# A fused wavelet, attention and feed-forward kernel: second bias on another engine, first loads and engine orders rewritten

## The chip, the core and the metric

The kernel runs on one core of one Trainium2 chip. The metric is the device time of one execution in microseconds (us). Before the change the median of three runs is 270.11 us (268.86 to 271.05).

## What is computed

The input x is 32 batches of 375 tokens of 256 numbers. A layer with two levels of a wavelet low pass (8 taps, stride 2), attention with one head, and a feed-forward part whose GELU is piecewise linear on fixed-point values. All of it is float32.

```python
y = jnp.swapaxes(x, 1, 2)
for _ in range(2):
    y = _afb1d_low(y, h0)              # 8 taps, stride 2: 375 -> 191 -> 99 tokens
h = jnp.swapaxes(y, 1, 2)
# attention on the normalized h
qkv = einsum('bnd,ed->bne', _layernorm(h), W_qkv)
h = h + softmax(q * D**-0.5 @ k.T) @ v
# feed-forward: float2fix rounds to multiples of 2**-8
u = float2fix(einsum('bsd,df->bsf', _layernorm(h), w1) + b1, 8)
u = float2fix(interp(u, 33 breakpoints of gelu on [-4, 4]), 8)
out = h + float2fix(einsum('bsf,fd->bsd', u, w2) + b2, 8)
```

## The kernel before

**Tiling.** The 32 batches are eight groups of four. Each batch's 99 tokens are kept as four blocks of 25, so a group has 400 columns (COLS). The 256 features are two chunks of 128 (d), the 1024 hidden ones eight chunks (c). Both levels of the low pass are one matrix, built at the start from the taps; TensorE applies it to x in `low_pass`. Products that need more than one pass of precision take each operand as a high part and a remainder (`_h`, `_l`): `three_pass` issues three matmuls per product.

**Stages of a group.** `low_pass` (psA), normalization, `transposes` (psB), `values`, `queries`, `scores`, `softmax`, `transpose_p`, `attend` (psA), `residual`, second normalization, `transposes(…, 1, psC)`, eight `up_chunk` (psH, two banks in turn), each followed by `quantize` on ScalarE with the first bias; then per half of four chunks on ScalarE and VectorE `segments`, `rests`, `gelu_here`, `gelu_next`, `slopes`, `rises`, `lines`, `unquantize`; then `down` (psB), `round_out`, `transpose_out` and `finish`, and the store.

**The second bias.** `down(e, d, q)` adds eight products for one half q of the hidden chunks and one half d of the features. After the last one a further matmul (L1254) adds b2, which lies as two rows in `b2_parts`, times `ones`. `round_out` on ScalarE then adds the constant ROUND_Q (a float32 number so large that the sum is rounded to a multiple of 1/256), into `rounded_t`, and `finish` on VectorE subtracts it again and adds the residual.

**Order.** Nothing schedules this kernel: for each engine the order is written out by hand in three functions. `opening` does group 0 in two halves (`half_…`) and leads groups 1 and 2 in; `iteration(k)`, for k = 1 to 5, does the feed-forward of group k, the attention of f = k + 1, the low pass of n = k + 2 and the end of e = k - 1; `closing` finishes groups 5 to 7. Engines wait on semaphores for one another. `pe.wait_ge(q_ready, …)` ahead of `transposes(n, 0, psB)` protects psB until both `round_out` of e have read it. `keep_busy` issues matmuls whose result nobody reads.

**Loads.** SyncE loads x of a group as four DMAs, one per block, into the one buffer `xs`; group 0 comes in two halves of two batches. The loads of the first half, of two thirds of W_qkv, of the second half, of the last third and of w1 wait for one another's landing. The load of group 1 waits for both low passes of group 0 (conv_done).

**The size test.** `column_norms` on TensorE and `size_up` on VectorE work out a bound on the hidden values from w1 and b1; `activation_size` and `sized` read its result (`large`) into registers. With this data the branches on it (`pe.If`, `dve.If`) are not taken.

## Time and profile before

| | before |
|---|---|
| median of three runs | 270.11 us |
| the profiled execution | 269.81 us |
| its span | 268.0 us |
| TensorE matmuls (PE) | 248.4 us busy, 93%, 1533 |
| VectorE (DVE) | 213.4 us busy, 80%, 364 |
| ScalarE (ACT) | 209.3 us busy, 78%, 307 |
| GpSimd (POOL) | 41.3 us busy, 15%, 68 |
| moved by DMA | 21.63 MB |
| mean granted TensorE clock | 0.986 |

The span is the time from the first to the last instruction of the profiled execution; some 1.8 us lie around it. PE is the matmul side of TensorE, PEld its weight loads, SP SyncE. Matmuls overlap, so the duration of one is longer than its share of the time. A granted clock of 1.00 is 2.4 GHz, of 0.50 it is 1.2 GHz. The chain of waits is followed back from the last instruction, at each step to what released it.

### The profile page before, as it was taken

The page shows a single profiled execution, that of the slowest core. Times are in us where ns is not written, and L with a number is a line of the kernel's source. Part 1 is how long each engine was busy: PE and PEld are TensorE (multiplying, and loading weights), DVE is VectorE, ACT ScalarE, POOL GpSimd, SP SyncE. Part 2 cuts the span into 40 slices and gives each one's busy share as a digit, 9 for nine tenths or more (in the row PEclk, how much of TensorE's full clock was granted, in tenths as well). Part 3 has the DMA queues.
Part 4 walks back from the last instruction along what each step waited for, and adds up shares of the span by engine and source line. Part 5 has one row for each costly group of instructions (what it writes and reads, how often), then busy time and mean ns, then how long its engine had stood idle before and what let it go on. Part 6 is the DMA issues. An engine that isn't in the chain of part 4 may idle for free.

```text
span 268.0 us, 4286 instructions
## 1 busy us (share of the span) xinstructions
PE 248.4 (93%) x1533; PEld 222.6 (83%) x1533; DVE 213.4 (80%) x364; ACT 209.3 (78%) x307; POOL 41.3 (15%) x68
## 2 busy tenths in 40 slices
PE   5899769989999999999999999999999999999781
PEld 5566339978889997999799979999799998988780
DVE  6535785388999969998699959996899798999932
ACT  1147588896899869986999699988998898788530
POOL 5040312020006000420024002400060004000000
PEclk9599999999999999999999999999999999999999
DMA  5889738100063023601190018101000200002012
GB/s 144 246 274 311 205 106 253 35 0 2 0 196 90 1 61 100 187 4 49 25 272 2 14 50 263 23 0 61 4 0 4 61 0 2 0 0 63 0 47 74
DMA packets 21530, 21.63 MB, mean 81 GB/s; under 512 B 1038, under 2 KB 21252, under 8 KB 21509
## 3 DMA queue, kind: packets, MB, share of 16 engines
q1 hardware_dynamic: 21274, 21.24, 27.9%
q8 instruction: 13, 0.21, 0.3%
q10 hardware_dynamic: 235, 0.11, 0.2%
q14 instruction: 8, 0.07, 0.1%
HBM read 18.10 MB, written 3.24 MB: 80 GB/s over the span
## 4 chain that ended last, share of the span: by engine, by line
PE 74%; DVE 10%; ACT 8%; issue 3%; DMA 1%; POOLq 1%; POOL 0%; DVEq 0%; ACTq 0%
PE psH L1161 20%; PE psB L1246 13%; PE psB L1161 7%; PE psC L1161 6%; PE psC L1215 5%; PE psA L1182 4%; PE psA L1229 4%; PE psC L1191 2%; PE psB L1191 2%; ACT gl_h L414 2%; PE psA L1261 2%; DVE g L956 1%; DVE seg L963 1%; PE psC L1222 1%; ACT kq L501 1%
## 5 line engine op out<-in xcount | busy, mean ns | idle before, releaser
L1246 PE MATMUL psB<-gl_h,w_h 128*128 128x400 f32 x128 | 45.8, 358 | 2.7 <-ACT gl_h L414 2.7
L1161 PE MATMUL psH<-x_h,w_h 128*128 128x400 f32 x128 | 46.5, 364 | 1.6 <-ACT kq L501 1.5
L1161 PE MATMUL psH<-x_h,w_l 128*128 128x400 f32 x128 | 44.1, 344 | 0.0
L1246 PE MATMUL psB<-gl_h,w_l 128*128 128x400 f32 x128 | 44.0, 344 | 0.0
L1161 PE MATMUL psH<-x_l,w_h 128*128 128x400 f32 x128 | 43.9, 343 | 0.0
L501 ACT ACTIVATE kq<-psH,b_q 128x400 int32<-128x400 f32 x64 | 37.3, 594 | 4.4 <-PE psH L1161 3.1
L367 POOL TENSOR_TENSOR vareps<-moments,eps 128x4 f32<-128x4 f32 x14 | 11.6, 831 | 161.6 <-DVE moments L887 161.6
L1161 PEld LDWEIGHTS psH<-x_h,w_h 128*128 128x128 f32 x128 | 24.0, 188 | 7.9 <-issue 5.0
L956 DVE SCALAR_TENSOR_TENSOR g<-kq,g 128x1600 f32<-128x1600 int32 x16 | 29.2, 1825 | 0.5
L963 DVE SCALAR_TENSOR_TENSOR seg<-g 128x1600 int32<-128x1600 f32 x16 | 29.0, 1814 | 0.1
L949 DVE TENSOR_TENSOR g<-g 128x1600 f32<-128x1600 f32 x16 | 29.0, 1811 | 0.0
L414 ACT ACTIVATE gl_h<-seg 128x1600 fp32r<-128x1600 int32 x16 | 24.7, 1546 | 3.4 <-DVE seg L963 3.4
L1246 PEld LDWEIGHTS psB<-gl_h,w_h 128*128 128x128 f32 x128 | 24.1, 188 | 3.7 <-ACT gl_h L414 1.8
L516 ACT ACTIVATE g<-seg,next_seg 128x1600 f32<-128x1600 int32 x16 | 25.9, 1619 | 0.0
L509 ACT ACTIVATE g<-seg 128x1600 f32<-128x1600 int32 x16 | 24.7, 1542 | 1.1 <-DVE seg L937 1.1
L1246 PEld LDWEIGHTS psB<-gl_h,w_l 128*128 128x128 f32 x128 | 24.1, 188 | 0.1
L1161 PEld LDWEIGHTS psH<-x_l,w_h 128*128 128x128 f32 x128 | 24.1, 188 | 0.0
L1161 PEld LDWEIGHTS psH<-x_h,w_l 128*128 128x128 f32 x128 | 24.0, 188 | 0.0
L937 DVE TENSOR_SCALAR seg<-kq 128x1600 int32<-128x1600 int32 x16 | 15.9, 994 | 5.4 <-ACT kq L501 5.4
L373 POOL TENSOR_TENSOR rstd<-vareps,minus_half 128x4 f32<-128x4 f32 x14 | 18.7, 1334 | 0.6
L414 ACT ACTIVATE t<-psC 128x800 f32<-128x800 f32 (+1 forms) x9 | 7.2, 797 | 12.2 <-PE psC L1161 10.9
L1161 PE MATMUL psB<-wv_h,x_h 128*100 128x256 f32 x56 | 16.2, 289 | 0.0
(154 smaller groups left out, 524.2 us busy)
## 6 DMA issues: line engine op xcount, KB each, us to landing
xs<-in_x SPq DMA_DIRECT2D x14, 512.0 KB, 5.7
xs<-in_x SPq DMA_DIRECT2D x7, 448.0 KB, 4.1
xs<-in_x SPq DMA_DIRECT2D x7, 384.0 KB, 7.4
out<-h SPq DMA_DIRECT2D x21, 100.0 KB
g<-in_L_ffn_w SPq DMA_DIRECT2D x2, 1024.0 KB, 7.5
xs<-in_x SPq DMA_DIRECT2D x4, 256.0 KB, 4.6
out<-h SPq DMA_DIRECT2D x7, 96.0 KB
seg<-in_L_attn_W_qkv SPq DMA_DIRECT2D x1, 512.0 KB, 3.8
```

The lines of the kernel that those rows point to most:

```text
L373: nc.gpsimd.tensor_tensor(rstd[:, n, :], vareps[:, n, :], minus_half[:, :], ALU.pow).then_inc(rstd_ready[n], 1)
L414: return nc.scalar.activation(dst, src, ACT.Copy, scale=scale)
L501: nc.scalar.activation(kq[:, q, c % HALF, :], psH[:, c % 2, 0:COLS], ACT.Identity, bias=b1_q[:, c:c + 1], scale=QUANT).then_inc(k_ready, 1)
L509: nc.scalar.activation(g0[:, half, chunks, :], seg[:, half, chunks, :], ACT.Gelu, scale=1.0 / QUANT)
L516: nc.scalar.activation(g1[:, half, chunks, :], seg[:, half, chunks, :], ACT.Gelu, bias=next_seg[:, 0:1], scale=1.0 / QUANT).then_inc(gelu_ ...
L937: nc.vector.tensor_scalar(seg[:, half, chunks, :], kq[:, half, chunks, :], -SEG, None, ALU.bitwise_and).then_inc(seg_ready, 1)
L949: nc.vector.tensor_tensor(g1[:, half, chunks, :], g1[:, half, chunks, :], g0[:, half, chunks, :], ALU.subtract).then_inc(slope_done, 1)
L956: nc.vector.scalar_tensor_tensor(out=g1[:, half, chunks, :], in0=kq[:, half, chunks, :], scalar=QUANT / SEG, in1=g1[:, half, chunks, :], o ...
L963: nc.vector.scalar_tensor_tensor(out=seg[:, half, chunks, :], in0=g0[:, half, chunks, :], scalar=QUANT, in1=g1[:, half, chunks, :], op0=AL ...
L1161: last = nc.tensor.matmul(dst, lhs(a, c), rhs(b, c), start=(n == 0), stop=(n == len(terms) - 1))
L1215: last = nc.tensor.matmul(psC[:, 0, b * P:b * P + PACK], t[:, c, b * P:(b + 1) * P], x1[:, c, b * PACK:(b + 1) * PACK], start=(c == 0), st ...
L1246: nc.tensor.matmul(dst, w[:, c, d * P:(d + 1) * P], gl_h[:, c, :], start=(c == 0 and w is w2_h), stop=False)
```

## The change

- The bias matmul goes. b2 is loaded as two more rows beneath b1 (`b_s`), transposed with it, and copied to `b2_q`, one number per feature. `round_out` moves from ScalarE to VectorE and adds b2 and ROUND_Q in one instruction. In `down`, the last product comes behind the branch.
- SyncE's first loads no longer wait for one another. x of group 1 is loaded in two halves, each after the low pass of the same half of group 0, ahead of w1; it was one load behind w1.
- The taps are loaded by ScalarE's queue: the half of them that each half of the partitions needs straight to its rows (`own_taps`), and all of them to `taps`. Two copies, four products and a memset on VectorE become one comparison and one product of 532 columns; GpSimd masks the rows without a tap.
- `qkv_high` and `qkv_low`, which counted both weights in order, become separate semaphores, so that the order of the two is free.
- The orders of all engines are rewritten. In `opening`, the second half goes ahead of the first from the attention on; `size_up` and `column_norms` go to the end of the opening; `half_values(0)` goes behind the second half's. In `iteration`, TensorE has one `up_chunk` ahead of `queries` and two more by `scores`, `down(e, 0, 0)` ahead of `low_pass`, and `transpose_out(e)` ahead of `up_chunk(k, 7)`. In `closing`, the last transposes use other PSUM tiles (psC and psH), and `finish` of groups 5 and 6 goes behind the last `lines`.

**SyncE, from its first instruction** (`seg` and `g` hold the raw weights). Before:

```order
L292 DMA taps<-in_L_tok_h 128x8
L296 DMA xs<-in_x 112x2x256
L296 DMA xs<-in_x 128x2x256 x2
L296 DMA xs<-in_x 96x2x256
L302 DMA seg<-in_L_attn_W_qkv 128x4x256
L296 DMA xs<-in_x 112x2x256
L296 DMA xs<-in_x 128x2x256 x2
L296 DMA xs<-in_x 96x2x256
L306 DMA seg<-in_L_attn_W_qkv 128x2x256
L308 DMA g<-in_L_ffn_w 128x2x1024
L276 DMA xs<-in_x 112x4x256
```

After:

```order
L294 DMA xs<-in_x 112x2x256
L294 DMA xs<-in_x 128x2x256 x2
L294 DMA xs<-in_x 96x2x256
L299 DMA seg<-in_L_attn_W_qkv 128x4x256
L294 DMA xs<-in_x 112x2x256
L294 DMA xs<-in_x 128x2x256 x2
L294 DMA xs<-in_x 96x2x256
L301 DMA seg<-in_L_attn_W_qkv 128x2x256
L305 DMA xs<-in_x 112x2x256
L305 DMA xs<-in_x 128x2x256 x2
L305 DMA xs<-in_x 96x2x256
L305 DMA xs<-in_x 112x2x256
```

The taps are gone from this queue; between the third piece of W_qkv (128x2x256) and w1 (128x2x1024) there are now the two halves of group 1.

**VectorE in one pass of the loop**, around the residual of group f, `h<-psA,rinv,y` (the BN rows ahead of it belong to group n, those behind it to group f; `seg<-kq` is `segments`, `kq<-kq` is `rests`). Before:

```order
L937 TENSOR_SCALAR seg<-kq 128x1600
L881 BN_STATS stats<-y 128x6 x4
L887 BN_AGGR moments<-stats 128x2 x4
L927 SCALAR_TENSOR_TENSOR h<-psA,rinv,y 128x256 x4
L970 COMPARE_AND_BRANCH
L972 SCALAR_TENSOR_TENSOR gl_l<-seg,gl_h 128x1600
L970 UNCONDITIONAL_BRANCH
L881 BN_STATS stats<-h 128x6 x4
L887 BN_AGGR moments<-stats 128x2 x4
L949 TENSOR_TENSOR g<-g 128x1600
L943 TENSOR_SCALAR kq<-kq 128x1600
L956 SCALAR_TENSOR_TENSOR g<-kq,g 128x1600
```

After:

```order
L862 BN_STATS stats<-y 128x6 x4
L868 BN_AGGR moments<-stats 128x2 x4
L918 TENSOR_SCALAR seg<-kq 128x1600
L908 SCALAR_TENSOR_TENSOR h<-psA,rinv,y 128x256 x4
L951 COMPARE_AND_BRANCH
L953 SCALAR_TENSOR_TENSOR gl_l<-seg,gl_h 128x1600
L951 UNCONDITIONAL_BRANCH
L962 TENSOR_SCALAR rounded_t<-psB,b_q 128x16x25
L862 BN_STATS stats<-h 128x6 x4
L868 BN_AGGR moments<-stats 128x2 x4
L924 TENSOR_SCALAR kq<-kq 128x1600
L962 TENSOR_SCALAR rounded_t<-psB,b_q 128x16x25
```

The statistics of group n are now ahead of the segments, one rounding (`rounded_t<-psB,b_q`) stands ahead of the statistics of group f and the other behind `rests`. The subtraction `g<-g`, the product `g<-kq,g` and so on follow below.

**VectorE at the end of the opening**, from the residual of group 1 (`h<-psA,rinv,y`) to the split of its second normalized tokens. Before:

```order
L927 SCALAR_TENSOR_TENSOR h<-psA,rinv,y 128x256 x4
L881 BN_STATS stats<-h 128x6 x4
L887 BN_AGGR moments<-stats 128x2 x4
L943 TENSOR_SCALAR kq<-kq 128x1600
L776 TENSOR_TENSOR x_l<-x,x_h 128x800
L894 TENSOR_SCALAR xn<-h,moments,rstd 128x256 x4
L937 TENSOR_SCALAR seg<-kq 128x1600
L776 TENSOR_TENSOR x_l<-psC,x_h 128x800
L949 TENSOR_TENSOR g<-g 128x1600
```

After:

```order
L908 SCALAR_TENSOR_TENSOR h<-psA,rinv,y 128x256 x4
L862 BN_STATS stats<-h 128x6 x4
L868 BN_AGGR moments<-stats 128x2 x4
L918 TENSOR_SCALAR seg<-kq 128x1600
L841 TENSOR_REDUCE bound<-psB 1x1
L842 TENSOR_SCALAR bound<-bound 1x1
L845 TENSOR_SCALAR bound<-bound 1x1
L848 TENSOR_SCALAR large<-bound 1x1
L855 TENSOR_LOAD large
L855 ISA x2
L875 TENSOR_SCALAR xn<-h,moments,rstd 128x256 x4
L763 TENSOR_TENSOR x_l<-x,x_h 128x800
```

The four rows that write `bound` and `large` and the load of the register, which stood far up in the opening, are now ahead of the normalization of group 1 (`xn<-h,moments,rstd`).

The diff, cut to its core:

```diff
             load_half(0)
-            sp.wait_ge(x_lead[0], 16 * BLOCKS // 2)
             sp.dma_start(wqkv_raw[:, 0:2 * DC, :], wqkv_v[:, 0:2 * DC, :]).then_inc(qkv_in, 16)
-            sp.wait_ge(x_rest[0], 16 * BLOCKS // 2)
             load_half(1)
-            sp.wait_ge(qkv_in, 16)
             sp.dma_start(wqkv_raw[:, 2 * DC:3 * DC, :], wqkv_v[:, 2 * DC:3 * DC, :]).then_inc(wv_in, 16)
-            sp.wait_ge(x_lead[1], 16 * BLOCKS // 2)
+            for i in range(2):
+                sp.wait_ge(conv_half[i], 1)
+                for j in range(BLOCKS):
+                    sp.dma_start(xs[0:x_rows[j], j, batches(i), :],
+                                 x_v[1, x_row[j]:x_row[j] + x_rows[j], batches(i), :]).then_inc(x_second[i], 16)
             sp.dma_start(w1_raw, w1.rearrange("(c p) f -> p c f", p=P)).then_inc(w1_in, 16)
-            load(Group(1))
             sp.dma_start(w2_raw, w2.rearrange("(c p) d -> p c d", p=P)).then_inc(w2_in, 16)
...
             def opening():
                 g1, g2 = Group(1), Group(2)
                 half_inverse_std(0, 0)
-                qk_high()
-                wv_high()
                 half_inverse_std(0, 1)
-                half_inverse_std(1, 0)
+                copy_wv_high()
+                copy_qk_high()
                 inverse_std(g1, 0)
                 half_inverse_std(1, 1)
+                half_inverse_std(1, 0)
                 inverse_std(g2, 0)
                 inverse_std(g1, 1)
...
-            act.dma_start(b1_s[:, :], b1.rearrange("(c p) -> c p", p=P)).then_inc(small_in, 16)
+            for side in range(2):
+                act.dma_start(own_taps[side * SIDE:(side + 1) * SIDE, :],
+                              h0[side * OWN:(side + 1) * OWN].partition_broadcast(SIDE)).then_inc(h0_in, 16)
+            act.dma_start(taps[:, :], h0.partition_broadcast(P)).then_inc(h0_in, 16)
+            act.dma_start(b_s[0:FC, :], b1.rearrange("(c p) -> c p", p=P)).then_inc(small_in, 16)
+            act.dma_start(b_s[FC:FC + DC, :], b2.rearrange("(c p) -> c p", p=P)).then_inc(small_in, 16)
...
-            for k in range(OWN):
-                last = nc.vector.tensor_scalar(first_placed[:, k, :], column_of, number_of[:, k:k + 1],
-                                               own_taps[:, k:k + 1], ALU.is_equal, ALU.mult)
...
+            nc.vector.tensor_tensor(first_placed, first_placed, own_taps.unsqueeze(2).broadcast_to(by_column),
+                                    ALU.mult).then_inc(band_steps, 1)
...
             def closing():
                 g5, g6, g7 = Group(NG - 3), Group(NG - 2), Group(NG - 1)
+                copy_v(g7)
+                copy_t(g7)
                 unquantize(g5, 0)
-                copy_t(g7)
-                copy_v(g7)
                 quantize(g6, 0)
                 softmax(g7)
...
+            def round_out(e, d):
+                dve.wait_ge(fo_done, DC * e.n + d + 1)
+                after(dve, ot_done, e.n)
+                nc.vector.tensor_scalar(rounded_t[:, d, :].rearrange("p (k l) -> p k l", l=LANE)[:, :, 0:BLOCK],
+                                        psB[:, d, 0:COLS].rearrange("p (k l) -> p k l", l=BLOCK), b2_q[:, d:d + 1],
+                                        ROUND_Q, ALU.add, ALU.add).then_inc(q_ready, 1)
...
                 moments_of(f, 1, h1[:, f.ring, :, :], h1_ready)
+                rests(k, 0)
+                round_out(e, 1)
                 slopes(k, 0)
-                rests(k, 0)
-                rises(k, 0)
                 normalize(f)
                 split_x1(n)
+                finish(e)
                 segments(k, 1)
                 split_x2(f)
+                rises(k, 0)
                 lines(k, 0)
-                finish(e)
...
+                lines(g7, 0)
+                round_out(g6, 0)
+                rests(g7, 1)
+                round_out(g6, 1)
+                slopes(g7, 1)
+                remainders(g7, 0)
+                rises(g7, 1)
+                lines(g7, 1)
                 finish(g5)
...
+                finish(g6)
                 remainders(g7, 1)
-                finish(g6)
+                round_out(g7, 0)
+                round_out(g7, 1)
...
                 if stop == FC:
-                    nc.tensor.matmul(dst, b2_parts[:, d * P:(d + 1) * P], ones[:, :],
-                                     start=False, stop=True).then_inc(fo_done, 1)
+                    last.then_inc(fo_done, 1)
...
                 pe.wait_ge(ones_made, 1)
-                keep_busy(psC[:, 0, 0:COLS], 13)
+                keep_busy(psC[:, 0, 0:COLS], 18)
                 lowpass_matrix()
-                transposed_b1()
+                keep_busy(psA[:, 0:2, :].rearrange("p b d -> p (b d)")[:, 0:COLS], 3)
                 half_low_pass(0)
-                pe.wait_ge(lowpass_made, 1)
-                keep_busy(psC[:, 0, 0:COLS], 2)
+                keep_busy(psH[:, 1, 0:COLS], 3)
                 product_qk()
...
-                column_norms()
-                pe.wait_ge(pt_half[0], 1)
-                half_transposes(1, 0, psC)
-                pe.wait_ge(bound_done, 2)
                 transposes(g1, 0, psB)
-                pe.wait_ge(pt_half[1], 1)
-                half_transposes(1, 1, psC)
                 pe.wait_ge(h1_half[0], 1)
                 pe.wait_ge(h1_half[1], 1)
                 low_pass(g2)
+                pe.wait_ge(pt_half[1], 1)
+                half_transposes(1, 1, psC)
+                pe.wait_ge(pt_half[0], 1)
+                half_transposes(1, 0, psC)
...
                 up_chunk(g0, 5)
+                pe.wait_ge(x1_ready, 3)
+                column_norms()
                 pe.wait_ge(k_ready, FC * 0 + 5)
                 up_chunk(g0, 6)
...
                 pe.wait_ge(x1_ready, k.n + 2)
                 values(f)
-                pe.wait_ge(x2l_ready, k.n + 1)
-                queries(f)
                 pe.wait_ge(k_ready, FC * (k.n - 1) + 7)
                 up_chunk(k, 0)
+                queries(f)
                 pe.wait_ge(k_ready, FC * (k.n - 1) + 8)
                 up_chunk(k, 1)
+                pe.wait_ge(k_ready, FC * k.n + 1)
+                up_chunk(k, 2)
                 pe.wait_ge(t_ready, k.n + 2)
                 scores(f)
...
                 pe.wait_ge(y_ready, k.n + 3)
                 attend(f)
+                down(e, 0, 1)
                 down(e, 1, 0)
-                down(e, 0, 1)
                 down(e, 1, 1)
-                pe.wait_ge(k_ready, FC * k.n + 3)
-                up_chunk(k, 4)
                 pe.wait_ge(k_ready, FC * k.n + 4)
                 up_chunk(k, 5)
                 pe.wait_ge(q_ready, DC * (k.n - 1) + 1)
```

## Rows read from the trace of the kernel before

**Rows 1.** Windows: stretch, its length, busy us of each engine, granted clock, DMA share, GB/s.

```profile
7.50:14.00 6.50, 6.24 (x23) 3.96 (x24) 3.23 (x12) 1.03 (x5) 0.91 (x2) 0.52 1.00 265
14.00:26.00 12.00, 11.49 (x70) 8.61 (x68) 5.78 (x16) 7.25 (x15) 2.53 (x4) 0.97 0.97 294
26.00:38.00 12.00, 8.18 (x51) 4.48 (x50) 9.01 (x31) 8.70 (x16) 3.55 (x8) 1.00 0.70 197
38.00:62.60 24.60, 23.00 (x150) 19.80 (x149) 16.03 (x37) 19.41 (x32) 3.37 (x6) 1.00 0.28 78
148.50:177.10 28.60, 28.60 (x189) 26.60 (x188) 24.65 (x40) 25.69 (x39) 4.83 (x6) 1.00 0.28 82
240.00:257.60 17.60, 14.88 (x85) 13.96 (x82) 16.05 (x12) 12.20 (x12) 0.00 (x0) 1.00 0.08 24
```

**Rows 2.** Chain of waits, loop: start us, us, engine and line, count.

```profile
111.20 0.18 PE psB L1254
...
148.54 2.81 PE psB L1161 x24
...
168.49 1.45 PE psB L1246 x8
170.12 2.17 PE psH L1161 x12
172.30 0.87 PE psB L1191 x8
```

**Rows 3.** Groups by form, ScalarE and VectorE: count, busy us, mean ns, idle before.

```profile
L529 ACT ACTIVATE rounded_t<-psB,round_q 128x400 f32<-128x400 f32 x16 | 9.6, 600 | 4.9 <-PE psB L1254 4.9
...
L776 DVE TENSOR_TENSOR x_l<-psC,x_h 128x400 fp32r<-128x400 f32 x2 | 1.1, 568 | 0.0
```

**Rows 4.** Timelines of VectorE and of GpSimd (POOL) in one pass.

```profile
151.22 1.22 DVE L980 SCALAR_TENSOR_TENSOR h<-psA,h 128x1024 f32<-128x1024 f32 x1
...
165.49 1.66 DVE L927 SCALAR_TENSOR_TENSOR h<-psA,rinv,y 128x256 f32<-128x256 f32 x4
167.19 1.40 DVE L881 BATCH_NORM_STATS2 stats<-h 128x6 f32<-128x256 f32 x4
...
170.73 0.99 DVE L943 TENSOR_SCALAR kq<-kq 128x1600 int32<-128x1600 int32 x1
...
165.47 0.20 POOL L367 TENSOR_TENSOR vareps<-moments,eps 128x4 f32<-128x4 f32 x1 [21.44 <-DVE moments L887]
...
169.18 1.69 POOL L367 TENSOR_TENSOR vareps<-moments,eps 128x4 f32<-128x4 f32 x1 [2.06 <-DVE moments L887]
```

**Rows 5.** Timeline of the start, TensorE: fillers and low-pass matrix.

```profile
1.34 4.01 PE L1114 MATMUL psC<-ones 128*128 128x400 f32 x13 [1.34 <-DVE ones L722]
...
7.51 1.08 PE L1119 MATMUL psC<-y 120*112 120x32 f32 x6 [2.16 <-DVE y L765]
```

**Rows 6.** Chain of waits, opening: taps, four low passes, start of the loop.

```profile
0.74 2.90 DMA taps<-in_L_tok_h
...
9.04 1.93 PE psA L1281 x8
...
15.07 1.04 PE psA L1281 x8
...
26.27 1.90 PE psH L1171 x16
...
38.38 1.85 PE psA L1182 x16
...
62.61 3.05 PE psB L1161 x24
```

**Rows 7.** Timelines of the opening: column norms and two normalizations.

```profile
33.02 1.08 PE L1153 MATMUL psB<-gl_l,column 128*2 128x512 f32 x4 [0.89 <-ACT gl_l L581]
...
36.91 0.73 DVE L794 TENSOR_SCALAR xn<-h,moments,rstd 128x256 f32<-128x256 f32 x2 [0.96 <-DVE large L868]
...
60.08 1.38 DVE L894 TENSOR_SCALAR xn<-h,moments,rstd 128x256 f32<-128x256 f32 x4
```

354 lines of the change are left out of this document (170 added, 184 removed).

## Prediction

> **What bounds the kernel now.** I read four views in this order: busy time by stretch, the chain of waits, the timelines of the opening, and the groups by form. The windows [rows 1] show three regimes. In one pass of the loop (148.5 to 177.1 us) TensorE is busy for all of its 28.60 us while VectorE works 24.65 and ScalarE 25.69: TensorE sets the pace, the other two have 3 to 4 us to spare. In 26 to 38 us TensorE is busy only 8.18 of 12 us: there the opening is a relay in which one engine waits for the next. In 7.5 to 14 us the granted clock is 0.52, so TensorE runs mostly at 1.2 GHz, and the DMA engines are fully used from there to 26 us (265 to 294 GB/s). The chain of waits [rows 2] confirms the loop: from 148.54, where a pass starts, its pieces are matmuls only. So time is to be had in three places: TensorE instructions in the loop, the relay before it (the loop starts at 62.61 [rows 6]), and the tail.
>
> **Second bias.** 16 bias matmuls go (two per group). Matmuls are pipelined; on the chain one of these costs 0.18 us, as its neighbours do (1.45 for eight) [rows 2]. The five passes lose 10 of them: 5 x 0.36 = -1.8 us. Two of the closing's six lie between the last product and the last rounding: -0.4 us. In exchange 16 roundings (600 ns each on ScalarE [rows 3]) go to VectorE. No row has that form there; below, a VectorE read of 400 psC columns takes 568 ns [rows 3], above, I take ScalarE's 600, so it is 0.5 to 0.6 us. VectorE's pass grows to about 25.8 us of 28.2, so it fits as a sum; the place is what matters.
>
> **The place of the roundings.** In a pass TensorE waits for both of them (q_ready) before the transposes of group k+2. The pieces ahead of those transposes are the same set as before without two bias matmuls, so TensorE is there 172.30 - 148.54 - 0.36 = 23.40 us into a pass [rows 2]. From the end of attend to there it has three blocks of down (1.45 each, and 0.1 between blocks) and one up_chunk (half of 2.17): 5.5 us [rows 2]. VectorE, in its new order, starts from the same end of attend: 0.1 us to see it, residual 1.66, rounding 0.52, statistics and aggregates 1.9 (from 167.19 until GpSimd can start on them, 169.18), rests 0.9 of its 0.99, rounding 0.6 [rows 3, 4]: 5.7 us. So TensorE waits about 0.2 us per pass, +1.0 us in five. The first pass starts with VectorE behind, since the new opening puts the bound on the weights (below) ahead of eight steps of group 0 and 1. Its idle time per pass, 28.60 - 24.65 = 3.95 us [rows 1], covers most of that; I take +0.3, between 0 and 1.
>
> **The start.** The taps are in after 2.90 us, at 3.64 [rows 6]. Now three small DMAs on ScalarE's queue replace the one on SyncE's, issued one after another beside the loads of x, and the last must land. Below, nothing is lost (3.64); above, they land with the first half of x (0.95 MB at 265 GB/s [rows 1], 3.6 us, so 7.3). I take 4.5, nearer to the row of a DMA that is as small. VectorE's steps behind them shrink: no copies, and one product of 532 columns instead of four of 133. From the taps to the matrix it took 3.9 us (3.64 to 7.51 [rows 5, 6]); I take 2.5, estimated from one step of 532 columns at the 568 ns of 400 [rows 3] and the small ones that stay, so the low-pass matrix starts at 7.0 instead of 7.51.
>
> **The clock.** Thirteen fillers take 4.01 us from 1.34; then TensorE idles 2.16 us, and in the next stretch the granted clock is 0.52 and the first half's low pass takes 1.93 us, where the same eight matmuls take 1.04 later [rows 1, 5, 6]. Eighteen fillers end near 6.3, leaving 0.7 us, with more fillers in the next gaps; I expect 2.4 GHz to hold. It is worth 0.9 us in the low pass and as much in the product of weights behind it, but the DMAs hide most. The Trainium skill (TensorE: Matmul & The Clock Gate, section What's actually happening) says that the half-rate clock is the default and that activity lifts it; here a trace row agrees, 0.52 behind an idle gap.
>
> **The loads.** SyncE waited for landings between its first loads; now it issues them back to back, so half 1 of x (0.95 MB behind 0.95 + 0.52 MB) lands near 12 us instead of after 14. Low pass of half 1: 15.07 before [rows 6], 12.0 now, -3 us. On GpSimd its inverse deviation no longer stands behind the cast of the value weights, and half_values(0) no longer stands ahead on TensorE: another us. So the low pass of group 1 runs at about 22 instead of 26.27 [rows 6]; its x, in two pieces ahead of w1, is in by then (4.6 MB from 3 us, about 19). The relay then runs as before with two halves reversed, 4 to 5 us earlier. Next comes low_pass(g2), 38.38 before [rows 6], so 33 or 34 by the relay. The wait of those transposes for the size test (bound_done) is gone too, at most the 2.8 us from norms to normalization [rows 7], so 32 to 33. Its load is queued behind w1 and w2: 6.7 + 1.9 MB from 3 us at 294 GB/s [rows 1] is in at 32.3. Both meet; I take 32.3, -6.0 us. ScalarE's and VectorE's splits of w1 and w2 are hidden by that wait and by values(g1).
>
> **What is given back.** From low_pass(g2) to the loop TensorE needed 62.61 - 38.38 = 24.2 us [rows 6], 1.6 of them idle in the stretch of 38 to 62.6 [rows 1]. Now two things come behind it that stood ahead: both half transposes (0.9, as eight in one piece [rows 2]) and column_norms (1.1 [rows 7]). And the bound on the weights is now worked out on VectorE just ahead of normalize(g1). The next normalization started 2.8 us behind the end of column_norms (33.02 + 1.08 to 36.91), and from a normalization's start to the end of its transposes 2.5 (60.08 to 62.61) [rows 7]: 5.3 us, over which TensorE has only chunks 6 and 7 and the transposes, 3.1 us. A new wait of 2.2 us replaces the old idle. 24.2 - 1.6 + 0.9 + 1.1 + 2.2, less 0.4 for two fillers that go, is 26.4, so the loop starts at 32.3 + 26.4 = 58.7: **-3.9 us**. Bounds: -2.5 (x in late, start late) to -5.5 (no wait at the norms).
>
> **The closing.** VectorE is its bound: 16.05 of 17.60 us busy [rows 1]. It gains four roundings (+2.1) before the last lines and sheds finish(g5) (-1.2, as long as the row of 151.22 [rows 4]) and about 0.6 of what it idles; ScalarE's softmax of group 7 stands behind one more unquantize (+0.3). With -0.4 from above: **+0.2**, bounds -0.5 and +1.0.
>
> **Sum.** -3.9 + 0.3 - 1.8 + 1.0 + 0.2 = -4.2 us. The profiled execution took 269.81 us (span 268.0), so 265.6 and a span of 263.8; against the median of 270.11, 0.3 above it, **265.9 us**.
>
> **Rivals.** (1) *The start slips.* The taps land with the first half of x at 7.3, or the clock falls anyway. The low pass starts 2 to 2.5 us later, and so does the first piece of group 1, leaving the queue idle. The relay loses about 2: 267.9. For it: no small DMA beside a large one is timed in this trace; against: 2.9 us for the taps. (2) *The opening's gain is spent before the loop*, because ScalarE's strict order (squares, copies, normalize) holds TensorE for 2 us more between queries and scores: 267.9. Against: TensorE is busy for 23.00 of the 24.60 us there [rows 1], and little of the old order made it wait. (3) *GpSimd is held off by VectorE.* Its first instruction of an inverse deviation took 1.69 us beside a VectorE subtraction and 0.20 alone [rows 4]. Now rests and slopes run as it wants to start; if each holds it, normalize(f) starts 1.1 us later, the split of x1 reaches TensorE 0.3 us late, and five passes cost +1.5: 267.4. The Trainium skill (SBUF — State Buffer, section SBUF: two separate sides) says that these two engines share a port pair and that the loser blocks for the whole instruction; the trace agrees as far as those two rows go. (4) *Slower: VectorE becomes the loop's bound.* Its 5.7 us against TensorE's 5.5 leave nothing: every microsecond by which residual or roundings are dearer is one per pass. From 0.8 us more per pass there is no gain; if each rounding holds 1.2 us (strided write from PSUM), five passes give +6.5 and the time is 272.4. For it: the form is unseen; against: no VectorE row of 400 columns exceeds 0.6.
>
> **Chances.** Forecast 0.50 (264.0 to 267.4), rival 1 0.17, rival 2 0.10, rival 3 0.08, rival 4 0.10, and 0.05 for 263 or below, where the wait at the norms vanishes too. A measurement tells about 1% (2.7 us, 267.4) from no change. Faster by more: the forecast, the lowest case, half of rival 3 and a third of rival 1, 0.65. Within 1%: the rest of those two and rival 2, 0.25. Slower: 0.10. The range of 8 in 10 reaches from 262.8 to 269.0; it leaves out rival 4, the tails of rivals 1 and 2 and part of the lowest case.
>
> **What would show it.** Right: loop from about 59 us; passes of 28.3 to 28.5 us; PEclk at 1.00 in 7 to 14 us; low_pass(g2) waiting for x near 32; a TensorE wait of about 2 us on xn before the first pass; roundings of 0.5 to 0.6 us. Wrong: taps after 5 us, passes above 28.6 with TensorE waiting on rounded_t, or a last VectorE line over 1 us later from the loop's end than before.

## The result and the profile after

The changed kernel is slower: 278.01 us (median of four runs, 277.88 to 278.36) against 269.95 us (four runs, 268.86 to 271.05), a ratio of 1.030 with an interval of 1.026 to 1.034. The profiled execution has a span of 276.2 us instead of 268.0.

| | before | after |
|---|---|---|
| TensorE matmuls (PE) | 248.4 us, 1533 | 252.1 us, 1537 |
| VectorE (DVE) | 213.4 us | 219.4 us |
| ScalarE (ACT) | 209.3 us | 201.8 us |
| mean granted clock | 0.986 | 0.973 |

Windows of the changed kernel (columns as in [rows 1]):

```profile
7.50:14.00 6.50, 2.50 (x13) 2.03 (x17) 2.35 (x11) 0.36 (x3) 0.00 (x0) 0.58 1.05 252
14.00:26.00 12.00, 11.19 (x68) 7.78 (x68) 4.56 (x14) 3.97 (x9) 2.99 (x6) 0.94 0.72 207
26.00:38.00 12.00, 10.09 (x58) 6.34 (x56) 7.25 (x21) 7.80 (x19) 2.84 (x4) 1.00 0.88 281
38.00:45.00 7.00, 6.01 (x38) 3.42 (x39) 4.73 (x12) 4.75 (x7) 1.82 (x4) 0.76 0.18 33
...
98.00:127.00 29.00, 28.81 (x190) 26.50 (x189) 25.89 (x44) 25.03 (x37) 4.03 (x6) 1.00 0.30 82
```

Where [rows 1] has TensorE busy for 6.24 of 6.50 us, it now works 2.50 and waits. The granted clock is low there as before (0.58, before 0.52), and once more in 38 to 45 us, where it was 1.00. In the loop TensorE is idle 0.19 us per pass.

Chain of waits of the changed kernel, opening (start us, us, what), answering to [rows 6]:

```profile
1.98 7.08 DMA taps<-in_L_tok_h
...
11.51 1.33 PE psC L1116 x6
...
14.00 1.71 PE psA L1283 x8
...
18.17 1.04 PE psA L1283 x8
...
38.99 1.67 PE psB L1188 x8
40.66 2.94 PE psA L1179 x16
...
68.37 3.04 PE psB L1158 x24
```

Two rows of the timeline of TensorE (in brackets the idle time ahead and what ended it), the low-pass matrix and the last transposes before the loop:

```profile
11.51 1.33 PE L1116 MATMUL psC<-y 120*112 120x32 f32 x6 [4.89 <-DVE y L754]
...
67.17 1.09 PE L1188 MATMUL psC<-ident,xn 128*128 128x128 f32 x8 [2.34 <-DVE xn L875]
```

The taps are in at 9.06 us; they were in at 3.64. The low pass of half 1 comes at 18.17 (15.07), low_pass(g2) at 40.66 (38.38), the loop at 68.37 (62.61).

Chain of waits at the end, changed kernel and then the kernel before, from the last lines(7,1):

```profile
260.73 1.84 DVE seg L944
...
262.59 1.55 ACT gl_h L415
...
264.18 4.77 PE psB L1244 x16
...
268.97 0.65 DVE rounded_t L962
...
270.42 0.69 DVE h L978
```

```profile
254.17 1.83 DVE seg L963
...
257.61 1.72 PE psB L1246 x8
...
259.52 1.45 PE psB L1246 x8
...
262.55 0.69 DVE h L989
```

The last 16 products take 4.77 us; before, they took 3.56 with two bias matmuls (257.61 to 261.17).

| stretch | before | after | difference |
|---|---|---|---|
| start to low pass of half 1 | 15.07 | 18.17 | +3.1 |
| to transposes(g1) | 20.76 | 20.82 | +0.1 |
| to low_pass(g2) | 2.55 | 1.67 | -0.9 |
| to the loop | 24.23 | 27.71 | +3.5 |
| five passes | 143.04 | 143.14 | +0.1 |
| last pass to the end of the span | 62.35 | 64.69 | +2.3 |

So the loss has three places: the start, the stretch from low_pass(g2) to the loop, and the closing. None is the loop. What in it is cause and what is echo, the chain alone does not tell; the runs below exchange single parts between the two kernels. Every chain and window is of one profiled execution; each ratio is to the kernel before, run beside it, with its interval.

### The profile page after: what moved, and what is told of

The parts are those of the page before. It is cut to its first block, busy times and chain, and to the rows that moved or that the text cites. A ratio compares the mean times of both kernels' runs of the same rounds, so it can differ in the third digit from the quotient of the medians.

```text
span 276.2 us, 4296 instructions
## 1 busy us (share of the span) xinstructions
PE 252.1 (91%) x1537; PEld 224.2 (81%) x1537; DVE 219.4 (79%) x371; ACT 201.8 (73%) x292; POOL 39.7 (14%) x68
## 4 chain that ended last, share of the span: by engine, by line
PE 56%; DVE 24%; issue 6%; ACT 4%; POOL 3%; DMA 3%; POOLq 1%; DVEq 1%; ACTq 0%
PE psH L1158 16%; PE psB L1158 6%; PE psC L1158 5%; PE psA L1179 4%; DVE stats L862 4%; PE psB L1244 4%; PE psC L1212 4%; PE psA L1226 4%; PE psB L1188 3%; DVE rounded_t L962 3%; DVE h L908 3%; DMA taps<-in_L_tok_h 3%; DVE kq L924 2%; DVE seg L944 2%; DVE g L930 2%
## 5 line engine op out<-in xcount | busy, mean ns | idle before, releaser
L1244 PE MATMUL psB<-gl_h,w_h 128*128 128x400 f32 x128 | 47.0, 367 | 2.5 <-ACT gl_h L415 2.5
L1244 PE MATMUL psB<-gl_h,w_l 128*128 128x400 f32 x128 | 45.0, 352 | 0.0
L368 POOL TENSOR_TENSOR vareps<-moments,eps 128x4 f32<-128x4 f32 x14 | 12.4, 888 | 173.0 <-DVE moments L868 173.0
L1244 PEld LDWEIGHTS psB<-gl_h,w_h 128*128 128x128 f32 x128 | 24.8, 194 | 3.3 <-ACT gl_h L415 2.5
L1244 PEld LDWEIGHTS psB<-gl_h,w_l 128*128 128x128 f32 x128 | 24.8, 194 | 0.2
L908 DVE SCALAR_TENSOR_TENSOR h<-psA,rinv,y 128x256 f32<-128x256 f32 x28 | 11.6, 477 | 7.1 <-PE psA L1226 4.2
L1158 PE MATMUL psB<-wv_h,x_l 128*100 128x256 f32 x56 | 15.7, 280 | 0.0
```

Source lines behind the costliest of these rows:

```text
L368: nc.gpsimd.tensor_tensor(vareps[:, n, :], moments[:, n, :, 1], eps[:, :], ALU.add).then_inc(vareps_done[n], 1)
L908: last = nc.vector.scalar_tensor_tensor(out=h1[:, f.ring, b, :], in0=psA[:, b, :], scalar=rinv[:, b:b + 1], in1=y[:, f.par, b, :], op0=ALU ...
L1158: last = nc.tensor.matmul(dst, lhs(a, c), rhs(b, c), start=(n == 0), stop=(n == len(terms) - 1))
L1244: return nc.tensor.matmul(dst, w[:, c, d * P:(d + 1) * P], gl_h[:, c, :], start=((c, w) == (0, w2_h)), stop=((c, w) == (FC - 1, w2_l)))
```

## The start: taps, clock and loads

**e1: taps at the head of SyncE's queue** (the changed kernel otherwise).

```diff
-            for side in range(2):
-                act.dma_start(own_taps[side * SIDE:(side + 1) * SIDE, :],
...
-            act.dma_start(taps[:, :], h0.partition_broadcast(P)).then_inc(h0_in, 16)
...
+            for side in range(2):
+                sp.dma_start(own_taps[side * SIDE:(side + 1) * SIDE, :],
...
+            sp.dma_start(taps[:, :], h0.partition_broadcast(P)).then_inc(h0_in, 16)
             wqkv_v = w_qkv.rearrange("(c p) d -> p c d", p=P)
             load_half(0)
```

> The three small loads of the taps moved from ScalarE's queue to the head of SyncE's, ahead of x; nothing else changed against the changed kernel (278.01 us). Theory A, the taps are late (9.06 us) because they share the DMA engines with the loads of x that were issued before them: now they land by 4.5 us, the low-pass matrix starts by 7.5 instead of 11.51, the clock does not fall, the loop starts 3 to 5 us earlier than 68.37, and the time is 273 to 275 us. Theory B, three broadcasts of so small pieces take 7 us wherever they stand: they land at 7 or later, x behind them, and the time is 278 us or more.

275.31 us (272.77 to 277.99), ratio 1.017 (1.010 to 1.024). Windows and, below, chain of waits of that run:

```profile
7.50:14.00 6.50, 5.14 (x28) 3.15 (x28) 2.06 (x11) 1.30 (x5) 0.91 (x2) 1.00 1.08 274
```

```profile
6.67 8.67 DMA xs<-in_x
...
15.48 1.10 PE psA L1283 x8
...
37.91 3.06 PE psA L1179 x16
...
65.75 3.04 PE psB L1158 x24
```

The clock stays up in 7.5 to 14 us, and the loop starts 2.6 us earlier. What then holds the low pass of half 1 is its x, which lands at 15.34; the last of its DMAs was issued only at 6.16 to 6.63, behind three DMAs of taps. In e8, with the same start, that x is in at 14.49.

**e2: x waits for the taps** (the taps on ScalarE's queue, as in the change).

```diff
+            sp.wait_ge(h0_in, 48)
             wqkv_v = w_qkv.rearrange("(c p) d -> p c d", p=P)
             load_half(0)
```

> The changed kernel, but SyncE issues its first load of x only when the taps have landed. Theory A: the taps, alone on the DMA engines, land 2.9 us behind their last issue (1.98), at 4.9 us; x follows 3 us later than it could, the low pass of the first half starts near 9.5 instead of 14.0, and the time is 274 to 276 us. Theory B: the taps still land at about 9 us, x lands at 13, and the time is 281 us or more.

278.93 us, 1.034 (1.029 to 1.040). The same three DMAs on the same queue, alone (chain of waits):

```profile
1.98 2.87 DMA taps<-in_L_tok_h
...
8.90 8.81 DMA xs<-in_x
```

They land 2.87 us after the issue instead of 7.08. So the lateness is contention with SyncE's loads, shown. The edit holds back W_qkv together with x, so it does not say which of the two it is. Other kernels with the start of the change have the same: 6.18 in e12, 6.20 in e15, 7.39 in e3. Holding x back only passes the lateness on to x (17.71).

**e12: the new start under the old orders**, that is taps, band, loads without waits and x of group 1 ahead of w1 of the change, in the kernel before.

```diff
-            sp.wait_ge(x_lead[1], 16 * BLOCKS // 2)
+            for i in range(2):
+                sp.wait_ge(conv_half[i], 1)
...
             sp.dma_start(w1_raw, w1.rearrange("(c p) f -> p c f", p=P)).then_inc(w1_in, 16)
-            load(Group(1))
```

> The kernel before with the new loads alone: taps by three DMAs on ScalarE's queue straight to their rows, the new computation of the band, no waits between SyncE's first loads, x of group 1 in two pieces ahead of w1. All orders of before, 13 fillers. Theory (these DMAs land among those of x): taps at 8 to 9 us instead of 3.64, matrix at 11 instead of 7.5, low pass of half 1 at 18 instead of 15, loop from 65 to 66, 272.5 us. Rival (the late taps are hidden by x, which lands at 15 anyway, and the loss of the changed kernel in the opening comes from its orders): loop from 63, 270.5 us.

279.84 us, 1.036 (1.033 to 1.039). Chain of waits:

```profile
1.98 6.18 DMA taps<-in_L_tok_h
...
21.05 7.74 DMA g<-in_L_ffn_w
...
74.29 3.04 PE psB L1167 x24
```

The loop starts 11.7 us late, much more than expected: w1 is now behind group 1's x and lands at 28.79, and ScalarE's old order has its copy of w1 ahead of the first softmax, so that it idles 3.98 us for that load. The new loads need the new orders. The theory's mechanism (late taps, 8.16) held, its price did not.

**e14: the old start under the new orders**, the reverse (one DMA of taps first, old band, old waits, w1 ahead of x of group 1; bias, loop and closing of the change).

```diff
-            act.dma_start(taps[:, :], h0.partition_broadcast(P)).then_inc(h0_in, 16)
...
+            sp.dma_start(taps[:, :], h0.partition_broadcast(P)).then_inc(h0_in, 16)
...
             sp.dma_start(w1_raw, w1.rearrange("(c p) f -> p c f", p=P)).then_inc(w1_in, 16)
+            load(Group(1))
```

> The changed kernel with the start of the kernel before: taps by one DMA at the head of SyncE's queue, the old computation of the band, the waits between the first loads, x of group 1 in one load behind w1. All new orders stay, and the bias. Theory (of the opening's 5.8 us, 2.5 to 3 come from the late taps and the rest from the new orders between low_pass(g2) and the loop): taps at 3.6, loop from 65 to 66 instead of 68.4, 275.3 us. Rival (the orders need the new loads, and with the old ones lose nothing): loop from 63, 273 us; other rival (w1 and x of group 1 in the old order cost nothing but also give nothing, and the orders lose all of it): 278 us.

274.57 us (272.61 to 276.88), 1.020 (1.015 to 1.025). Windows and chain of waits of its profiled execution, which was its shortest:

```profile
7.50:14.00 6.50, 4.71 (x31) 3.08 (x34) 1.74 (x6) 1.56 (x5) 0.91 (x2) 1.00 1.01 276
```

```profile
8.34 5.38 DMA xs<-in_x
...
13.85 1.10 PE psA L1277 x8
...
34.74 1.08 PE psB L1182 x8
...
62.71 3.05 PE psB L1152 x24
```

With the taps at 3.6 us the 18 fillers do what the prediction said: the clock holds from 7.5 to 14 us, and the relay is 1.1 us earlier at transposes(g1) (34.74 against 35.83) and 2.6 at low_pass(g2) (35.73). All of that is given back before the loop (62.71 against 62.61). From low_pass(g2) to the loop it takes 27.0 us, without a low clock, where the kernel before takes 24.2; 2.34 us of it are the wait behind the size test, which is the same in the changed kernel, e1, e8 and e14. No run takes the size test out of that place.

Beside the changed kernel (68.37) the start is worth 5.7 us in this execution. Other executions with the same start and opening give less: in e16 and e17 (below) low_pass(g2) took 3.54 and 3.57 us instead of 1.92 and the first values 3.75 and 3.81, both at a lower clock, and the loop began at 67.04 and 66.19. In e16 low_pass(g2) also started 2.3 us later (38.06): the low pass of half 1 ran at 14.54 and at a lower clock (1.94 us instead of 1.10), and x of group 2, whose load waits for the low pass of group 1, landed only at 37.92. So from this start the same instructions reach the loop between nothing and 4.4 us later than before, and the start's share of the loss is 1.3 to 5.7 us.

**e10, e18 and e11: the loads alone.** e10 takes SyncE's four waits out of the kernel before, e18 out of e14; e11 puts the second half of x ahead of W_qkv in the kernel before.

```diff
             load_half(0)
-            sp.wait_ge(x_lead[0], 16 * BLOCKS // 2)
...
-            sp.wait_ge(x_rest[0], 16 * BLOCKS // 2)
...
-            sp.wait_ge(qkv_in, 16)
...
-            sp.wait_ge(x_lead[1], 16 * BLOCKS // 2)
```

> The kernel before without SyncE's four waits between its first loads, nothing else. Theory (the first 3 MB are bound by the rate of the DMA engines, which share it among all that is issued, so the second half of x lands at 14 to 15 us with or without the waits): loop start within 0.5 us of before, 269 to 270.5 us. Rival (what the prediction took: the waits leave queue time unused, the second half lands near 12): low pass of half 1 up to 2 us earlier, 268.5 us.

> The changed kernel with the old start, but without SyncE's four waits between the first loads. Theory (loads issued together share the rate, so what is needed first comes later: the second half of x lands at 15.3 as in the run with the taps at the head instead of 13.7; the old orders hid that behind the weights' product at 1.2 GHz, the new ones do not): low pass of half 1 at 15.4, loop 1.6 us later or more, 276.2 us. Rival (as under the old orders the waits make no difference): low pass at 13.9, 274.6 us.

And e11:

```diff
             load_half(0)
+            load_half(1)
...
             sp.dma_start(wqkv_raw[:, 0:2 * DC, :], wqkv_v[:, 0:2 * DC, :]).then_inc(qkv_in, 16)
-            sp.wait_ge(x_rest[0], 16 * BLOCKS // 2)
-            load_half(1)
```

> The kernel before with the second half of x loaded ahead of both pieces of W_qkv. Theory (shared rate, about 270 GB/s): both halves of x, 1.9 MB, are in at about 10 us, the first piece of W_qkv near 12.5; the product of weights stands ahead of the low pass of half 1 on TensorE and now waits for it, so that the low pass comes at 15 again or a little later: 270 us, within 1 us. Rival: the weights' product is late by 2 us and everything with it, 272 us.

e10: 269.88 us, 0.998 (0.996 to 1.001), low pass of half 1 at 15.07 and loop at 62.66. e18: 273.82 us, 1.012 (1.008 to 1.016); half 1 at 13.61, so my theory for it fell and its rival held. That half 1 comes later in e1 (15.48) and e8 (14.62) is therefore not due to the missing waits. Two differences are left, and no run tells them apart: three DMAs of taps ahead in the queue, so that x is issued from 2.63 us instead of 1.21, and x of group 1, which follows from 10.4 us while half 1 is still landing. e11: 271.05 us, 1.004 (1.001 to 1.006), half 1 at 16.31. e11 does not touch the number of waits; it loses a little because the product of weights now waits for W_qkv (in at 12.48). The waits that the change removed gave and cost nothing that was measured.

## The orders of the opening

**e6: the whole opening of before**, that is its loads, its band and the order of every engine up to the loop, with the new bias, loop and closing. Of TensorE's order, for one place:

```diff
                 up_chunk(g0, 5)
-                pe.wait_ge(x1_ready, 3)
-                column_norms()
                 pe.wait_ge(k_ready, FC * 0 + 5)
```

> The changed kernel with the whole opening of before (loads, taps, orders of all engines up to the loop), but the new loop and the new closing. Theory: the loop starts at 62.6 again, passes are 28.58 as in the changed kernel, closing +2.3 as there: 272.2 us. If the slow closing is only an echo of the late start it is 62.4 instead of 64.7 and the time is 270.

273.01 us, 1.010 (1.006 to 1.015): 5 us less than the changed kernel, by its opening alone. The loop starts at 63.90 (62.61 before; here too low_pass(g2) ran at the lower clock, 3.18 us instead of 1.85), its passes take 28.60 us, and the end comes 64.65 us behind the last pass, as in the changed kernel (64.69): the closing's loss is not an echo of the late start.

**e8: values behind scores** (on e1; ScalarE's copies for them are moved to match).

```diff
                 half_transposes(1, 0, psC)
-                pe.wait_ge(x1_ready, 2)
-                values(g1)
...
                 scores(g1)
+                pe.wait_ge(x1_ready, 2)
+                values(g1)
```

> As the run with the taps at the head of SyncE's queue, and in the opening values(g1) on TensorE behind scores(g1) instead of ahead of queries(g1); on ScalarE the two halves of x_h ahead of the copy of y of group 2 and the copy of the values behind softmax. Theory (the chain from low_pass(g2) over queries, scores, softmax and attend sets the loop's start; values of 2.9 us was put into it): scores 1.5 us earlier (46.5 instead of 48.0), loop from 64.3 instead of 65.75, 273.7 us. Rival (VectorE's order, the bound on the weights ahead of normalize(g1), sets the start): loop at 65.7, 275.3 us.

278.39 us, 1.032 (1.028 to 1.037). Chain of waits:

```profile
46.60 2.00 PE psC L1212 x16
48.60 2.85 PE psB L1158 x24
...
65.49 1.41 PE psC L1188 x8
66.89 4.13 PE psB L1158 x24
```

The scores came 1.4 us earlier, as expected (46.60 against 48.01), and the loop 1.1 later: the 2.85 us of values now lie between scores and attend, where nothing hides them either. TensorE then still idled 2.34 us for the normalization behind the bound on the weights, and the clock was low in both rows that follow (1.41 and 4.13 us; 1.09 and 3.04 at the full clock in the changed kernel). The lower clock accounts for 0.3 us of the 1.1; the theory fell.

## The bias and the loop

**e5: the bias alone**, in the kernel before.

```diff
+                round_out(e, 0)
                 slopes(k, 0)
+                round_out(e, 1)
                 rests(k, 0)
```

> The kernel before with the second bias alone: b2 in b_s and b2_q, no bias matmul, both roundings on VectorE (in the loop behind the statistics of group f, one ahead of and one behind slopes). Loads, taps and all orders of before. Theory (the loss lies in the start, in the opening's order and in the closing's, not in the bias): passes of 28.2 us instead of 28.56, since TensorE reaches the transposes of group k+2 6.4 us behind attend and VectorE needs 5.9; start of the loop as before (62.6), closing within 0.7 us; 268.0 us, ratio 0.993. Rival (the roundings on VectorE cost more than the matmuls give): passes 28.6 or longer and the closing 1 us longer, 270.5 or more.

276.81 us, 1.026 (1.022 to 1.029); passes of 29.43 us (121.60 to 151.04), 0.87 more than before. Timeline of VectorE in one pass:

```profile
142.09 0.60 DVE L956 TENSOR_SCALAR rounded_t<-psB,b_q 128x400 f32<-128x400 f32 x1
142.61 1.82 DVE L924 TENSOR_TENSOR g<-g 128x1600 f32<-128x1600 f32 x1
144.34 0.63 DVE L956 TENSOR_SCALAR rounded_t<-psB,b_q 128x400 f32<-128x400 f32 x1
144.88 0.98 DVE L918 TENSOR_SCALAR kq<-kq 128x1600 int32<-128x1600 int32 x1
145.90 1.83 DVE L931 SCALAR_TENSOR_TENSOR g<-kq,g 128x1600 f32<-128x1600 int32 x1
147.64 1.38 DVE L869 TENSOR_SCALAR xn<-h,moments,rstd 128x256 f32<-128x256 f32 x4
```

And the transposes of TensorE that need the last of these rows (timeline, idle time in brackets):

```profile
149.08 1.09 PE L1181 MATMUL psC<-ident,xn 128*128 128x128 f32 x8 [0.74 <-DVE xn L869]
```

From the residual to the normalization VectorE has no gap, so both roundings (1.2 us) go into the pass, less the 0.36 of the matmuls, and TensorE idles for them. This is what the prediction's fourth rival says, that VectorE becomes the loop's bound, but by another wait and with roundings of 0.6 us, not 1.2: I had priced TensorE's wait at the transposes of group k+2 and not the one at the last transposes of the pass, which need that normalization. In the new order rises(k, 0) stands behind the normalization, and this wait is gone (the changed kernel's only idle time in a pass is the one shown next); that it is this move that removes it, no run tests alone.

**e3: the second rounding ahead of rests** (the changed kernel otherwise). The pass of the changed kernel first, as a timeline of VectorE and TensorE (in brackets the idle time ahead and what ended it):

```profile
143.81 1.66 DVE L908 SCALAR_TENSOR_TENSOR h<-psA,rinv,y 128x256 f32<-128x256 f32 x4 [0.72 <-issue]
145.39 0.63 DVE L962 TENSOR_SCALAR rounded_t<-psB,b_q 128x400 f32<-128x400 f32 x1
...
148.63 0.63 DVE L962 TENSOR_SCALAR rounded_t<-psB,b_q 128x400 f32<-128x400 f32 x1
...
149.37 1.06 PE L1188 MATMUL psB<-ident,xn 128*128 128x128 f32 x8 [0.19 <-DVE rounded_t L962]
```

```diff
                 moments_of(f, 1, h1[:, f.ring, :, :], h1_ready)
-                rests(k, 0)
                 round_out(e, 1)
+                rests(k, 0)
                 slopes(k, 0)
```

> The changed kernel with the second rounding of each pass ahead of rests on VectorE. Theory: TensorE's wait for that rounding (it sees it at 23.59 us of a pass, 0.19 later than it could go on) and the restart behind the wait (0.2) are what eats the two bias matmuls; a pass then takes 28.2 us instead of 28.58, and the time falls by 1.5 to 2.0 us. Rival: VectorE or ScalarE bounds the pass elsewhere, and the pass stays at 28.5 or more with the time within 0.5 us.

Passes of 28.28 us instead of 28.58: the wait of 0.19 us and the start behind it cost 0.30. The time did not fall with them: 278.94 us, 1.034 (1.031 to 1.038). In its profiled execution the loop began at 69.94 (taps at 9.37); with the same opening it began at 68.37 in the changed kernel and at 69.02 in e4. A gain of 1.5 us in the loop is no more than this start varies.

## The closing

**e4: twelve fillers ahead of the last 16 products** (the changed kernel otherwise).

```diff
                 down(g7, 1, 0)
+                keep_busy(psH[:, 0, 0:COLS], 12)
                 down(g7, 0, 1)
```

> The changed kernel with twelve fillers (matmuls that nobody reads) between the last but one and the last pair of down, where TensorE idled from 261.8 to 264.18 us. Theory: the idle gap let the clock fall to 0.50, and the last sixteen products took 4.77 us instead of 3.2; with the fillers PEclk stays at 1.00 there and the time falls by 1.3 to 1.6 us. Rival: the clock falls for another reason, or the fillers end late, and the time stays or rises.

Chain of waits of that run:

```profile
265.44 3.19 PE psB L1244 x16
...
270.10 0.69 DVE h L978
```

The products take 3.19 us instead of 4.77, and the fillers do not hold them up: their operand from ScalarE is ready at 265.38. But the time is 279.74 us, 1.038 (1.035 to 1.041), and from the last finish (270.79) to the end pass 7.2 us instead of 5.1. Something else stood behind the clock.

**e16 and e17: what it is.** Both are e14 with the twelve fillers; e17 also moves finish(g5).

```diff
                 rises(g7, 0)
+                finish(g5)
                 segments(g7, 1)
...
                 lines(g7, 1)
-                finish(g5)
                 finish(g6)
```

> The changed kernel with the old start, and 12 fillers on TensorE in the gap ahead of the last 16 products. Theory (two things lengthen the end: a slower clock in those products, and behind it the stores of groups 5 and 6, which the late finish of both sends out together with the last ones; where the fillers take the first away, the second shows): products 3.2 us instead of 4.75, but from the last finish to the end 7 us instead of 5.4, total as without the fillers within 0.5 us, 274.5 us. Rival (only the clock): 1.5 us less, 273.0 us.

> As the run beside it with the old start and the fillers, and finish of group 5 ahead of segments(7,1) instead of behind the last lines, so that its 396 KB go out 10 us earlier. Theory (stores bound the end): from the last finish to the end 5 us instead of 7, while the last lines come up to 1.2 us later; 273 us, 1 to 1.5 us less than its neighbour. Rival (the stores do not bound the end): 1 us more than its neighbour, since VectorE's chain has one more instruction.

e16: 276.45 us, 1.020 (1.015 to 1.025), products 3.19 us, 6.8 us from the last finish (268.90) to the end. e17: 274.65 us, 1.013 (1.008 to 1.018), 4.85 us from the last finish (269.25), though its last products came 1.1 us later in the closing (53.80 against 52.68). So the late finish of groups 5 and 6 sends the stores of three groups out together, and where the clock is not in the way these bound the end.

Two kernels without these fillers say the same, for in their profiled executions the clock held in the last products by itself, behind an idle time of 2.15 to 2.17 us as in the changed kernel (us, from the traces; in the kernel before the products include two bias matmuls):

| kernel | last pass to the end | last 16 products | last finish to the end |
|---|---|---|---|
| before | 62.4 | 3.56 | 4.8 |
| changed | 64.7 | 4.77 | 5.1 |
| e14 | 65.0 | 4.75 | 5.4 |
| e2 | 64.6 | 3.19 | 6.5 |
| e6 | 64.7 | 3.19 | 6.6 |
| e4 | 65.3 | 3.19 | 7.2 |
| e16 | 64.8 | 3.19 | 6.8 |
| e17 | 64.0 | 3.20 | 4.85 |

In the kernels of this table that have the closing of the change (all but the first and e17) the end comes 64.6 to 65.3 us behind the last pass, whether the products are slow or fast. What the clock gives back, the stores take. Only e17, with both gone, gains, and its products still start 1.8 us later than those of the kernel before (53.80 against 51.96).

**e7, e9, e13 and e15: roundings and the handover.** e7 has opening and closing orders of before with the bias on VectorE throughout; e9 keeps, for groups 5 to 7, the bias matmuls and ScalarE's roundings too, so that only the loop is new; e13 is e9 with this edit of ScalarE's closing:

```diff
+                copy_v(g7)
+                copy_t(g7)
                 unquantize(g5, 0)
-                copy_t(g7)
-                copy_v(g7)
```

> Opening and closing orders of before, the bias on VectorE, the new loop with the second rounding ahead of rests. Theory: loop from 62.6, passes 28.28 (first pass within 0.5), closing within 0.7 us of before: 268.3 us, ratio 0.994. Rival (the new loop's order leaves group state later for the closing, so that the closing is 2 us longer whatever its own order): 270.5.

> Opening and closing of before in every order, load and computation, the bias matmuls and ScalarE's roundings kept for groups 5 to 7; only in the loop (groups 0 to 4) the bias goes with the roundings on VectorE, in the new loop's order with the second rounding ahead of rests. Theory (the closing is a chain of VectorE's instructions, so each rounding put into it adds its 0.63 us; the loop has room for it): loop from 62.7, passes 28.3, closing 62.4 as before, so 1.2 us less than before: 268.6 us, ratio 0.995. Rival (the new loop hands over later on VectorE, and the closing is 2 us longer whatever stands in it): 270.5 us or more.

> As the run that changes the loop only, and in the closing ScalarE copies the values and the scaled queries of group 7 (copy_v, copy_t) ahead of unquantize of group 5 instead of behind it. Theory (the new loop leaves VectorE's lines of the last half later, unquantize waits for them, and the scores of group 7 wait 2.5 us for copy_t behind it): that wait goes, the closing takes 63 to 64 us instead of 66.3, 268.8 us, ratio 0.996. Rival (VectorE, not this wait, sets the closing): 270.5 to 271.4 us as before the move.

e7: 275.07 us, 1.019 (1.014 to 1.025); e9: 271.40 us, 1.004 (1.002 to 1.006). Both start the loop at 62.7 to 63.1 and lose in the closing (67.7 and 66.3 us; before 62.35), first at scores(g7), which waited 2.52 us for the copy of t in e9 (0.46 in e13): the new loop leaves lines(5,1) later, unquantize waits for them, and the copy stood behind it. The rival of both expectations was right in part. **e13: 268.48 us (eleven runs) against 269.83, ratio 0.9954 (0.9927 to 0.998): half a per cent faster than the kernel before, and the only kernel here whose interval lies below 1.** Its loop starts at 62.78, its passes take 28.14 us (chain of waits):

```profile
62.78 3.04 PE psB L1172 x24
...
91.11 2.84 PE psB L1172 x24
...
119.25 2.85 PE psB L1172 x24
```

and its closing 63.1. By the traces a part of its gain is not the bias. Its passes are 0.42 us shorter than before, those of e7, with the same order of the loop, 0.25 (28.31). The difference is in single blocks of TensorE: twelve matmuls of queries take 2.13 us in e9 and e13, and 2.19 in e7 and in the changed kernel. e7 and e9 differ on TensorE only outside the loop, and in the tiles that hold b2; why these matmuls follow one another faster stays open. It is worth 0.17 us per pass, 0.85 in five, of the 1.35 that e13 gains.

From e9 to e7 the last lines do not move (54.3 and 54.4 us behind the last pass); e7's products take 4.72 us.

**e15: bias matmuls and ScalarE's roundings under the new closing order** (ScalarE).

```diff
                 gelu_next(g7, 1)
+                round_out(g6, 0)
+                round_out(g6, 1)
                 unquantize(g7, 0)
```

> The changed kernel with the bias matmuls and ScalarE's roundings for groups 5 to 7 alone (the new orders, the new start and the new loop stay; ScalarE's roundings stand where the kernel before has them). Theory (of the closing's 2.3 us about 2 are the four roundings ahead of VectorE's last lines, the rest a slower clock in the last products): closing 62.5 to 63 us instead of 64.7, 276 us, ratio to before 1.023. Rival (the new order of the closing or the clock makes it long, not the roundings): closing 64.5, 278 us.

279.51 us, 1.037 (1.033 to 1.042), closing 65.2. The roundings on VectorE were not what made the closing long: without them its last lines ended 51.6 us behind the last pass, with them 51.1. The theory fell.

## Why the prediction was wrong

It gave 265.9 us and a range up to 269.0; measured were 278.0. By its own steps:

- **"The start", taps in at 4.5 us: this step failed.** They were in at 9.06, beyond the bound of 7.3 as well. I took the row of a DMA that ran alone for one that runs beside SyncE's loads of x and W_qkv; e2 shows 2.87 us alone and the changed kernel 7.08 beside them. The first rival named the mechanism and priced it at 2 us. The band's own time was sized well: 2.45 us from 9.06 to 11.51 (2.5). The Trainium skill (DMA: Bandwidth & Descriptors, section Issuing engines are not separate DMA queues) says that DMAs run on the same 16 DMA engines and interleave, whichever engine issued them; the trace agrees, 7.08 us against 2.87.
- **The clock.** With the taps late, TensorE idled 4.89 us instead of 0.7 and the clock fell (0.58 in 7.5 to 14 us). With early taps it held there (1.00 in e1 and e14), so this was right on its condition.
- **"The loads": half 1 at 12.0 us failed too.** It came at 18.17, behind the late taps. With the old start it comes at 13.85 (e14), and removing the waits moved it by 0.2 us (13.61 in e18) or not at all (15.07 in e10): the step that has the waits cost 2 to 3 us of load is wrong by itself. The relay was not 4 to 5 us earlier at group 1's low pass, but 3.3 later (29.56 for its second half), and 1 earlier in e14 (25.31). low_pass(g2) at 32.3 became 40.66, and 35.73 in e14, where it waited for the relay and not for its x.
- **"What is given back": 26.4 us.** Measured 27.7, of which 1.1 are low_pass(g2) at the lower clock (2.94 instead of 1.85). The wait on the size test was 2.34 us of TensorE (2.2), so this step was right. What I left out is that the clock can be low behind such a wait in one piece: here at low_pass(g2), behind 2.64 us ahead of transposes(g1), and in other executions at the first values, behind the 2.34.
- **First pass** +0.3: it took 28.83 us, before 28.81. None of it came; the lower bound of 0 was the value.
- **The loop** gave +0.1 us in five passes; the sum of -1.8 and +1.0 was -0.8. The matmuls give 0.28 per pass (28.56 to 28.28 in e3), where the sum has 0.36, and the wait costs 0.30 instead of 0.2. The step was right in kind and mis-sized by 0.1 in each term.
- **"The closing" +0.2** became +2.3, so this step failed too. In this execution the last lines came 0.7 later, the products took 1.2 longer at a lower clock, and from the last finish to the end 0.3 more. Without the lower clock the end would not have come earlier: with fast products the stores held it (e2, e6, e4). The step looked at VectorE alone, and not at when the late finish of groups 5 and 6 lets the stores start.
- **Rivals.** The first came true and was dearer than its 2 us: 2.6 by e1, 1.3 to 5.7 by e14, e16 and e17. The second, that the opening's gain is spent before the loop, happened in e14, where the new orders reach low_pass(g2) 2.6 us early and the loop not at all; but not for its reason, since between queries and scores TensorE has no gap there. The third did not show: the rounding explains the pass (e3). The fourth is false for the new order (passes 28.58) and came true in its outcome under the old one (29.43), by another wait.

In short: the opening was to give 3.9 us and took 5.8, and the closing took 2.3. Close to half of the opening's loss comes from three small DMAs issued beside large loads, with the idle TensorE and the lower clock behind them: e1 gets 2.6 us of it back by moving them alone. Most of the rest is the longer stretch from low_pass(g2) to the loop. The prediction sized it nearly right (26.4; 27.0 in e14), but the earlier loads that it set against it did not come.

## What to carry to other kernels

Small DMAs that everything waits for are better issued before the large ones, and should be few: beside the loads of x and W_qkv the last of three took 6.2 to 7.4 us instead of 2.9, and three of them at the head of the queue let x be issued 1.4 us later. Price a change of order by the chain from one wait to the next and by the longest idle piece that it leaves on TensorE, not by sums of busy time. And when a late step is moved behind the critical one, look at what it releases (here the stores), and at the first instruction after the loop that waits for it.

## What was not expected of the hardware

Identical openings ran with different granted clocks: in e14, e16 and e17 the same 16 matmuls of low_pass(g2) took 1.92, 3.54 and 3.57 us, each time behind transposes for which TensorE had waited 2.64 us (in e16 a further 0.51 for x), and the starts of the loop differed by up to 4.3 us. The last 16 products did the same: 4.77 us in the changed kernel and 3.19 in e2 and e6, behind the same idle time. Why the clock fell in some and not in others stays open. And the stores: with the late finishes of the changed kernel the DMA engines moved 96 to 144 GB/s from 265 to 275 us, and it is the amount still to be stored there, 1.2 MB for three groups, that set the end once the products were fast.
